# Bilinear query features of a token mixer: an elementwise multiply by corner weights, or matmuls with a constant weight table

## What was changed

The corner table lies on other axes: the 128 partitions now hold corner-row and column, that is 2 row corners x 2 column corners x 32 grid columns, and the free axes hold the 32 grid rows and the 64 channels. For each grid row one matmul takes the 128x64 corner values as its stationary operand and multiplies them with a constant 128x32 table, in which each grid column has its four weights. The result, 64 channels x 32 queries, lands in the PSUM bank `pB`; 16 grid rows make a half, and ScalarE copies each half to `qf`. The projection is then one matmul for each tile of 128 queries, on 64 partitions. GpSimd's multiply is gone, and the corners of image b+2 are loaded during image b.

```diff
-        corner_w = sb("corner_w", [P, 2, QUERIES])
+        lerp_w = sb("lerp_w", [P, GRID, GRID])
-        wqo = sb("wqo", [P, NW])
+        wqo = sb("wqo", [CH, NW])
-        qc = sb("qc", [P, 2, QUERIES])
+        qc = sb("qc", [P, GRID, CH])
+        qf = sb("qf", [CH, QUERIES])
...
# SyncE
                if due(2 * b):
-                    sp.wait_ge(qo_ready, 2 * b)
+                    sp.wait_ge(lerp_full, 2 * b)
...
+            def body(b, par, nxt, nxt2):
+                if nxt2:
+                    load_corners(b + 2)
...
# GpSimd
-            def weight_corners(b):
-                pool.wait_ge(qc_in, 16 * (b + 1))
-                nc.gpsimd.tensor_tensor(qc[:], qc[:], corner_w[:], ALU.mult).then_inc(qc_weighted, 1)
...
-            def body(b, par, nxt):
-                if nxt:
-                    weight_corners(b + 1)
-
+            def body(b, par, nxt, nxt2):
                 pool.wait_ge(idx_ready, b + 1)
...
# TensorE
+            def lerp(b, half):
+
+                if half == 0:
+                    pe.wait_ge(qc_in, 16 * (b + 1))
+                    if due((b - 3) * CHUNKS + 2):
+                        pe.wait_ge(mix_read, (b - 3) * CHUNKS + 2)
+                else:
+                    pe.wait_ge(qf_ready, 2 * b + 1)
+                for j in range(GRID // 2):
+                    y = half * GRID // 2 + j
+                    mm = nc.tensor.matmul(pB[0:CH, j * GRID:(j + 1) * GRID], qc[:, y, :], lerp_w[:, y, :],
+                                          start=True, stop=True)
+                mm.then_inc(lerp_full, 1)
+
             def queries(b, half):
 
+                pe.wait_ge(qf_ready, 2 * b + half + 1)
                 if half == 0:
-                    pe.wait_ge(qc_weighted, b + 1)
...
                     t = 4 * half + j
-                    for x in range(2):
-                        mm = nc.tensor.matmul(pA[:, j * NW:(j + 1) * NW], qc[:, x, t * P:(t + 1) * P], wqo[:],
-                                              start=(x == 0), stop=(x == 1))
+                    mm = nc.tensor.matmul(pA[:, j * NW:(j + 1) * NW], qf[:, t * P:(t + 1) * P], wqo[:],
+                                          start=True, stop=True)
...
# turn_x3, the next to use pB, waits for qf_ready when there is a next image
...
             def before(b, t, nxt, nxt2):
...
                 if t == 0:
+                    if nxt:
+                        lerp(b + 1, 1)
...
# at the end of slot 7's before, ahead of the projection of the next tile
+                    if nxt2:
+                        lerp(b + 2, 0)
...
# TensorE's start
+                lerp(0, 0)
+                lerp(0, 1)
                 queries(0, 0)
                 queries(0, 1)
...
                 turn_samples(1, 1)
+                lerp(1, 0)
...
# ScalarE
+            def move_features(b, half):
+                act.wait_ge(lerp_full, 2 * b + half + 1)
+                if due(2 * b):
+                    act.wait_ge(pA_full, 4 * (b - 1) + half + 1)
+                at = half * QUERIES // 2
+                nc.scalar.activation(qf[:, at:at + QUERIES // 2], pB[0:CH, :], ACT.Copy).then_inc(qf_ready, 1)
...
                 if t == 0:
+                    if nxt:
+                        move_features(b + 1, 1)
...
+                if t == 7 and nxt2:
+                    move_features(b + 2, 0)
```

More of the change, by code:

```diff
@@ L166, in build @@
         sel = sb("sel", [P, PAIRS, P])
-        SAMPLING_CONSTS = [(corner_w, wtab), (wqo, wqo_in), (bo1, bo1_in), (lng, lng_in), (lnb, lnb_in),
+        SAMPLING_CONSTS = [(lerp_w, wtab), (wqo, wqo_in), (bo1, bo1_in), (lng, lng_in), (lnb, lnb_in),
                            (bo2, bo2_in), (ref_pix, reftab), (ident, ident_in), (wo2, wo2_in), (wkv, wkv_in)]
@@ L253, in build @@
         qc_in = sem("qc_in")
-        qc_weighted = sem("qc_weighted")
+        lerp_full = sem("lerp_full")
+        qf_ready = sem("qf_ready")
         pA_full = sem("pA_full")
@@ L329, in schedule @@
             for b in range(4):
-                body(b, b % 2, True)
+                body(b, b % 2, True, True)
             with eng.Fori(0, (BATCH - 6) // 2) as i:
[L333 to L336, removed]
+                body(2 * i + 4, 0, True, True)
+                body(2 * i + 5, 1, True, True)
+            body(BATCH - 2, 0, True, False)
+            body(BATCH - 1, 1, False, False)
             tail()
@@ L344, in load_corners @@
                 if due(2 * b):
-                    sp.wait_ge(qo_ready, 2 * b)
-                sp.dma_start(qc[:], qcorn[bass.ds(b, 1)].rearrange("o p x q -> p (o x) q")).then_inc(qc_in, 16)
+                    sp.wait_ge(lerp_full, 2 * b)
+                sp.dma_start(qc[:], qcorn[bass.ds(b, 1)].rearrange("o p y c -> p (o y) c")).then_inc(qc_in, 16)
             def load_text(b, par):
@@ L371, in start @@
                     sp.dma_start(dst[:], src).then_inc(consts_in, 16)
+                load_corners(1)
                 sp.wait_ge(cleared, 2)
-            def body(b, par, nxt):
-                if nxt:
-                    load_corners(b + 1)
+            def body(b, par, nxt, nxt2):
+                if nxt2:
+                    load_corners(b + 2)
                 load_text(b, par)
@@ L426, in body @@
                         ).then_inc(gather_in[t], 16)
-            schedule(pool, start, body, lambda: None)
+            schedule(pool, lambda: None, body, lambda: None)
         @block.tensor
@@ L541, in mix, with turn_x3 @@
                     mm.then_inc(mix_full, 1)
-            def turn_x3(f, c):
+            def turn_x3(f, c, nxt):
                 pe.wait_ge(x2n_ready, f * TOKT + CT * (c + 1))
@@ L546, in turn_x3 @@
                     pe.wait_ge(x3_ready, f * CHUNKS + c)
+                elif nxt:
+                    pe.wait_ge(qf_ready, 2 * (f + 3) + 2)
                 for j in range(CT):
@@ L609, in experts_down, with before @@
                 mm.then_inc(full_of(*use), 1)
-            def before(b, t, nxt):
+            def before(b, t, nxt, nxt2):
                 M, E, R = active("mixer", b), active("experts", b), active("rest", b)
@@ L622, in before @@
                     if E:
-                        turn_x3(f, 0)
+                        turn_x3(f, 0, nxt)
                     if R:
@@ L626, in before @@
                     if E:
-                        turn_x3(f, 1)
+                        turn_x3(f, 1, nxt)
                 if t == 2:
@@ L672, in after @@
                     if E:
-                        turn_x3(f, 2)
+                        turn_x3(f, 2, nxt)
                         for c in range(CHUNKS):
@@ L718, in start, with body @@
                 turn_samples(1, 1)
+                lerp(1, 0)
                 pe.wait_ge(consts_in, 16 * len(CONSTS))
-            def body(b, par, nxt):
+            def body(b, par, nxt, nxt2):
                 for t in range(TILES):
-                    before(b, t, nxt)
+                    before(b, t, nxt, nxt2)
                     if nxt or t < TILES - 1:
@@ L735, in tail @@
                     for t in range(TILES):
-                        before(b, t, False)
+                        before(b, t, False, False)
                         after(b, t, False)
@@ L854, in before, with after @@
                     move_gates(f, 0)
-            def after(b, par, t, nxt):
+            def after(b, par, t, nxt, nxt2):
                 M, E, R = active("mixer", b), active("experts", b), active("rest", b)
@@ L897, in after @@
                     expert_relus(f, 1, 1)
+                if t == 7 and nxt2:
+                    move_features(b + 2, 0)
             def start():
+                move_features(0, 0)
+                move_features(0, 1)
                 queries_out(0, 0)
@@ L907, in start, with body @@
                 move_samples(1, 1)
+                move_features(1, 0)
                 act.wait_ge(consts_in, 16 * len(CONSTS))
-            def body(b, par, nxt):
+            def body(b, par, nxt, nxt2):
                 for t in range(TILES):
@@ L913, in body @@
                     exponential(TILES * b + t)
-                    after(b, par, t, nxt)
+                    after(b, par, t, nxt, nxt2)
                     if t < TILES - 3:
@@ L925, in tail @@
                         before(b, b % 2, t, False)
-                        after(b, b % 2, t, False)
+                        after(b, b % 2, t, False, False)
             schedule(act, start, body, tail)
@@ L1454, in _constants @@
     axis = np.stack([1.0 - hi, hi])
-    w = axis[:, None, :, None] * axis[None, :, None, :]
-    wtab = np.repeat(w.reshape(2, 2, QUERIES), CH, axis=0).astype(np.float32)
+    wtab = np.zeros((2, 2, GRID, GRID, GRID), np.float32)
+    for yc in range(2):
+        for xc in range(2):
+            for gx in range(GRID):
+                wtab[yc, xc, gx, :, gx] = axis[yc] * axis[xc, gx]
     gy, gx = np.meshgrid(_REF_COORD, _REF_COORD, indexing="ij")
@@ L1464, in _constants @@
     return {
-        "wtab": wtab,
```

(9 more changed lines are left out.)

## The program it belongs to

```python
q_feat = bilinear_sample(feature_map, ref[:, :, None, :])[:, :, 0]   # 1024 queries x 64 channels
queries = q_feat @ W_q.T
h = gelu(layer_norm(q_feat @ W_o1 + b_o1, ln_g, ln_b))
off = (h @ W_o2 + b_o2).reshape(B, Nq, NHEAD, 2) * OFFSET_SCALE
sampling_points = ref[:, :, None, :] + off * scale
sampled = bilinear_sample(feature_map, sampling_points)              # 8 points a query
# keys and values of the 8 points, softmax over them: an attention output for each query;
# then 77 text tokens are appended, and a state-space mixer and a mixture of experts follow
```

## The kernel as it stood

| | before |
|---|---|
| median of 3 runs | 1776.95 us (1775.62 to 1779.73) |
| span of the profiled execution | 1778.6 us |
| TensorE busy | 1399.7 us (79%) |
| VectorE busy | 1389.3 us (78%) |
| ScalarE busy | 715.5 us (40%) |
| GpSimd busy | 1274.9 us (72%) |
| chain that ended last, by engine | GpSimd 53%, issue 20%, TensorE 14%, VectorE 9%, ScalarE 2%, DMA 1% |
| idle time of GpSimd ahead of the gathers | 330.3 us, of which 308.5 us are issue |

### Its profile

The page is one execution under the profiler, slowest core; times in us unless marked ns, Lnnn a source line. Parts: engine busy times, 40 slices in busy tenths (PEclk is TensorE's granted clock), DMA queues, the critical chain, the costliest instruction groups (busy, mean ns, idle before and its releaser), DMA issues.

```text
span 1778.6 us, 28736 instructions
## 1 busy us (share of the span) xinstructions
PE 1399.7 (79%) x8672; PEld 1116.0 (63%) x8672; DVE 1389.3 (78%) x3746; ACT 715.5 (40%) x1937; POOL 1274.9 (72%) x1052
## 2 busy tenths in 40 slices
PE   1343676888888888888887888887878888889897
PEld 1343565766767676766766676665757676767574
DVE  4376878879798888979798888979698898987422
ACT  0212224353453525353453535353353535353532
POOL 4788887877787788877777788877777787874000
PEclk9966778999999999999899999999899999999999
DMA  3332323233333423233332423333332323231000
GB/s 113 106 105 80 113 81 114 82 96 103 97 106 91 122 81 112 84 98 101 100 100 86 123 79 100 96 100 100 99 107 81 120 81 102 84 100 52 5 5 9
DMA packets 75336, 160.71 MB, mean 90 GB/s; under 512 B 38688, under 2 KB 40224, under 8 KB 72992
## 3 DMA queue, kind: packets, MB, share of 16 engines
q0 software_dynamic: 49152, 134.28, 25.6%
q1 hardware_dynamic: 26016, 24.39, 4.5%
HBM read 154.09 MB, written 4.51 MB: 89 GB/s over the span
## 4 chain that ended last, share of the span: by engine, by line
POOL 53%; issue 20%; PE 14%; DVE 9%; ACT 2%; DMA 1%; DVEq 0%; POOLq 0%; SPq 0%; ACTq 0%
POOL G L423 52%; DVE g L1110 2%; PE pA L449 2%; PE ring L606 2%; PE ring L585 2%; PE ring L581 2%; PE ring L594 2%; POOL qc L406 2%; PE kv L481 1%; DMA G<-in_fm_rows,idx 1%; PE pA L536 1%; DVE av L1140 1%; DVE states L1211 1%; ACT G L775 1%; PE ring L608 1%
## 5 line engine op out<-in xcount | busy, mean ns | idle before, releaser
L423 POOL DMA_INDIRECT G<-in_fm_rows,idx x1024 | 1195.2, 1167 | 330.3 <-issue 308.5
L481 PE MATMUL kv<-wkv,sT 128*128 128x128 f32 x2048 | 295.4, 304 | 174.2 <-DVE prodv L1133 166.0
L481 PEld LDWEIGHTS kv<-wkv,sT 128*128 128x128 f32 x2048 | 272.9, 214 | 211.2 <-DVE prodv L1133 123.8
L1098 DVE TENSOR_TENSOR G<-G,w 128x1536 f32<-128x1536 f32 (+1 forms) x128 | 250.2, 1955 | 84.9 <-DMA G<-in_fm_rows,idx 84.7
L775 ACT ACTIVATE G<-G,w 128x64 f32<-128x64 f32 x640 | 161.5, 335 | 348.4 <-DMA G<-in_fm_rows,idx 343.9
L829 ACT ACTIVATE a<-ring,b 128x384 f32<-128x384 f32 x288 | 163.9, 579 | 155.8 <-PE ring L585 100.3
L581 PE MATMUL ring<-X,w 128*128 128x384 f32 x288 | 132.8, 562 | 76.0 <-ACT a L829 43.2
L1110 DVE TENSOR_TENSOR g<-G 128x1024 f32<-128x1024 f32 x128 | 172.6, 1348 | 0.7 <-ACT G L775 0.7
L766 ACT ACTIVATE sT<-tbank 128x512 f32<-128x512 f32 x256 | 136.7, 584 | 62.5 <-PE tbank L470 62.4
L470 PE MATMUL tbank<-ident,g 128*128 128x128 f32 x1024 | 139.0, 281 | 21.0 <-DVE g L1110 21.0
L470 PEld LDWEIGHTS tbank<-ident,g 128*128 128x128 f32 x1024 | 123.3, 148 | 35.2 <-DVE g L1110 21.9
(11 more groups left out here) (134 smaller groups left out, 2210.3 us busy)
## 6 DMA issues: line engine op xcount, KB each, us to landing
qc<-in_qcorn SPq DMA_DIRECT2D x16, 1024.0 KB, 5.0
G<-in_fm_rows,idx POOLq DMA_INDIRECT x1024
out<-fin SPq DMA_DIRECT2D x32, 96.0 KB, 2.2
corner_w<-in_wtab SPq DMA_DIRECT2D x1, 1024.0 KB, 6.9
out<-fin SPq DMA_DIRECT2D x16, 64.0 KB
w<-in_w_in SPq DMA_DIRECT2D x2, 192.0 KB, 2.5
H<-in_txt SPq DMA_DIRECT2D x16, 19.2 KB
out<-fin SPq DMA_DIRECT2D x16, 19.2 KB
```

What stands on the lines that cost most here:

```text
L423: nc.gpsimd.indirect_dma_start(out=G[:, t, k * 4 * CH:(k + 1) * 4 * CH], out_offset=None, in_=fm_rows, in_offset=bass.IndirectOffsetOnAxis ...
L481: mm = nc.tensor.matmul(kv[:, k, :], sT[t % 2][:, k, :], wkv[:], start=True, stop=True)
L1098: V.tensor_tensor(view, view, w4[par][:, t, at:].unsqueeze(2).to_broadcast([P, 4 * POINTS - at, CH]), ALU.mult).then_inc(g_weighted, 1)
```

## A guess before measuring

GpSimd's gathers and multiply set the pace, 98 to 99 us a batch, the VectorE-TensorE-ScalarE loop just behind. About 3.2 us a batch, 48 us, less some 5 us of start left 43 to 45 us: 1732 us, between 1708 and 1755 us.

## Measured

Faster: a run takes 3.7% less time than it did.

| | before | after |
|---|---|---|
| median of 4 runs each, side by side | 1778.34 us | 1712.70 us (1710.14 to 1717.48) |
| ratio to before, 95% interval | | 0.9631 (0.9609 to 0.9654) |
| span of the profiled execution | 1778.6 us | 1712.7 us |
| TensorE busy | 1399.7 us | 1417.2 us |
| VectorE busy | 1389.3 us | 1320.5 us |

What follows compares the result with a forecast made beforehand.

Steps and rivals of the forecast that it cites:

- The direction: Whole kernel: faster by over 0.2% with chance 0.90, within 0.2% 0.03, slower by over 0.2% 0.07.
- a second harm: VectorE's neighbour sum beside GpSimd's multiply takes 5.44 us, delaying the index write; without the multiply about 4.1 us shorter.
- What TensorE would take back: 32 small matmuls a batch, less 8 saved, add at most 6.6 us of TensorE; 1 to 1.5 us taken back.
- the steady part: Batch after batch, past the start: about 3.2 us a batch gained after what is taken back, 48 us in all.
- The start: Before the first gather: 32 matmuls and two copies in line replace 4.5 us of multiply, some 5 us longer.
- The removed gap: GpSimd's multiply between two batches' gathers: 4.1 to 4.7 us gained each, 62 to 70 us over 15 if nothing else bound.
- What comes back: Small matmuls in the loop through VectorE, TensorE and ScalarE: 1 to 1.5 us a batch lost again.

## Afterwards

### Why the prediction was right, and where its terms were off

**The direction and the main cause: right.** The forecast was 1732 us, between 1708 and 1755 us, because GpSimd's queue of gathers hardly ever stood still and the multiply stood in it; 1712.7 us lies near the lower edge. The main cause of the gain is GpSimd's time: the multiply stood between the gathers of one image and the next. The 15 gaps between the gathers of two images shrank from 79.4 us to 11.3 us. With GpSimd alone held for each image, by waiting on two spare gathers, and VectorE left alone, the kernel took 1766.3 us, 53.6 us more than after the change; that hold makes 14 us more of gaps than the multiplies alone did, so by estimate their share is about 43 us. With a multiply of the old length put back on a spare tile it took 1775.8 us beside 1780.5 us for the kernel before.

**VectorE's stall beside the multiply: seen, but smaller than it looks.** The prediction counted a second harm: beside a multiply VectorE's neighbour sum took 5.44 us in place of its usual 1.2 us, and the index write stood behind it. Such a stall stood beside every multiply, 4.2 to 5 us long beside 14 of the 16 and shorter beside two, and the change took 68.8 us off VectorE's busy time. But with VectorE held 3.9 us an image directly behind the index write, where 9 of the 14 stalls lay, the kernel took 1710.3 us, as much as without. Held directly ahead of the write it took 1747.3 us, 2.1 us an image more than after the change, beside a start that is 3.7 us longer. Only 5 of the 14 stalls lay there, so some 10 us of the gain can be put to it, by estimate; in the kernel before the five gaps with late indices are 13.2 us longer than five others. GpSimd's time and this stall are not two sums to be added: a run with only the one gives 53.6 us, and most of the other falls into VectorE's waits for gathers, which fell from 83.2 to 40.4 us when VectorE was held behind the write.

**What TensorE would take back: the term that was mis-sized.** The prediction took 32 small matmuls an image, less 8 saved, at no more than 0.276 us each, that is at most 6.6 us of TensorE; it found that much of this would fit into TensorE's waits, and took 1 to 1.5 us an image back. The bound was too high. The rows of the small matmuls in the kernel after (weight load, then matmul, ns min/median/max; the trace has two records for each of the 512), and one group of 16 in its timeline:

```profile
L438 PEld LDWEIGHTS pB<-lerp_w,qc x1024: 132/138/231, 9.0 to 1406.6; 128*64 128x64 f32 x171
L438 PE MATMUL pB<-lerp_w,qc x1024: 222/223/316, 9.0 to 1406.6; 128*64 128x32 f32 x171
...
531.54 2.05 PE L438 MATMUL pB<-lerp_w,qc 128*64 128x32 f32 x32
```

A record lasts 0.223 us, but the next starts 0.058 us after it, so a group of 16 matmuls takes 2.05 us. All small matmuls kept TensorE busy for 76.0 us and the projections for 44.7 us, against 78.7 us for the projections before: 42 us more, 2.6 us an image. Little of that reached the time. With one wide matmul in place of each 16, which works out all 16 grid rows of a half from the corners of one, half of the small matmuls' time went, 2.4 us an image, and the steady part became only 0.33 us an image shorter. By doubling, an estimate, all of them cost about 0.7 us an image. From the first gather to the end of the last one the time fell by 57.7 us, 3.8 us an image, where 3.2 us was forecast.

**What was really given back: not foreseen.** The gaps became 68.1 us shorter, but the time from the first gather to the end of the last only 57.7 us. The rest went into the gathers: the 1024 of them took 10.1 us longer, 1205.3 us against 1195.2 us. A gather usually takes 0.95 us, and those that take longer than 1.1 us, 224 of 1024, all overlap one of VectorE's two large instructions on `G`, the weighting (126) or else the sum (98). Why the gathers took longer is not shown. More of them did not get long: before it was 226. Part of it may be spread: the run with the wide matmuls has the same gaps, 11.3 us, and 1200.5 us of gathers.

**The start: wrong in sign.** The prediction compared 4.5 us of multiply with 32 matmuls and two copies and came to 5 us more. The first gather starts 5.8 us earlier. Up to the query features it is no longer than before: from the landing of the constants to the first VectorE instruction on the features it took 14.6 us before and 14.4 us after, since the projection needs half the matmuls, and the constants landed 1.3 us earlier. What it missed is that in the old start the multiply of the *second* image fell into the index chain of the first. The timeline of the kernel before:

```profile
29.71 4.49 POOL L406 TENSOR_TENSOR qc<-qc,corner_w 128x2048 f32<-128x2048 f32 x1 [14.93 <-DMA qc<-in_qcorn]
29.72 4.63 DVE L1024 TENSOR_TENSOR o<-o,lnb 128x128 f32<-128x128 f32 x1
...
41.69 1.12 POOL L423 DMA_INDIRECT G<-in_fm_rows,idx  x1 [7.48 <-DVE idx L1078]
```

And of the kernel after:

```profile
28.29 0.29 DVE L1052 TENSOR_TENSOR o<-o,lnb 128x128 f32<-128x128 f32 x1
...
35.92 1.09 POOL L415 DMA_INDIRECT G<-in_fm_rows,idx  x1 [28.05 <-DVE idx L1106]
```

The same instruction takes 4.63 us and then 0.29 us: 4.3 us of the 5.8 us. The prediction knew this stall from the steady part and did not look for it in the start, where VectorE had no wait for gathers to absorb it. In the run with a multiply of the old length put back, the first multiply ran at 9.8 us, before the index chain, and the first gather started at 36.2 us.

**The sum.** Forecast: 48 us in the steady part less 5 us of start, 43 to 45 us. Measured: 57.7 us, plus 5.8 us of start, plus 2.4 us in the stretch behind the last gather, which lies between 151 and 155 us in all eight traces of this study and is taken as spread. The removed gap was sized well: 62 to 70 us if nothing else bound, 68.1 us measured. What comes back was sized too high, 15 to 22 us against 10 us, and it was put down to the matmuls, while the rows show it in longer gathers; the start had the wrong sign. All these misses lay on the same side, and the range was just wide enough to hold them.

### What to carry to other kernels

Where one engine's queue runs without a break for nearly the whole kernel, an instruction that sits in it was worth most of its own length here (with GpSimd alone held, 68.7 us more of gaps made the kernel 53.6 us slower), even if the engine is busy only 72% by the page: another 20% of the chain here is issue between its gathers. Price work that is moved to another engine by what a whole group of it takes, not by one record times the count, and then by that engine's waits: 32 matmuls of 0.223 us took 4 to 5 us an image in place of 7, and most of that was hidden. A stall found once between two engines should be looked for at each instance of the pair, above all in the start, and weighed by whether the stalled engine had a wait further on to pay from.

### What the runs showed of the hardware

Beside GpSimd's multiply with both inputs in SBUF, some VectorE instructions stood still until it ended, and others ran as if it were not there. A sum of 1.2 us with two SBUF inputs started 0.17 us after the multiply and ended 1.08 us after the multiply's end, and small instructions of 0.2 to 0.3 us ended 0.04 to 0.15 us after it. But beside the multiply of the kernel before that starts at 231.24, two reduces, with one SBUF input, and a scan, which reads PSUM too, took their usual 0.66, 0.25 and 0.90 us; only the small `shifted` behind them, with two SBUF inputs, waited:

```profile
231.24 4.54 POOL L406 TENSOR_TENSOR qc<-qc,corner_w 128x2048 f32<-128x2048 f32 x1
...
231.73 0.90 DVE L1211 TENSOR_TENSOR_SCAN states<-decay,states,ring 128x333 f32<-128x333 f32 x1
232.55 0.25 DVE L1124 TENSOR_REDUCE smax<-scores 128x8 f32<-128x64 f32 x1
232.83 3.04 DVE L1128 TENSOR_TENSOR shifted<-scores,smax 128x64 f32<-128x64 f32 x1
```

The Trainium skill, page "SBUF — State Buffer", section "Who interferes with whom", states that GpSimd's read and write port are a pair that it shares with VectorE, that a VectorE instruction with two SBUF inputs contends with a GpSimd instruction that reads SBUF, and that one in a two-port mode blocks or is blocked for the whole instruction, by who issued first. The traces agree as to the full wait, with 4.88 us for a 128x9 instruction that takes 0.30 us without the multiply; they do not settle who came first, since by the record that one starts 0.31 us ahead of the multiply.

The other way round, all 224 long gathers in the kernel after overlap VectorE's weighting or sum of `G`, both with two SBUF inputs, and take up to 3.07 us in place of 0.95 us, while of the 48 gathers that met only reduces of the spare tile, in the run that held VectorE behind the index write, none took over 1.1 us. In that run gaps rose by 30 us and gathers fell by 28 us, with 206 long gathers in place of 224: time that GpSimd waited for indices nearly cancelled against shorter gathers. That they are one contention in two forms is not shown.

GpSimd's multiply of 128x2048 floats took 4.52 us with two different inputs and 3.61 us with the same tile as both. The Trainium skill, page "GPSIMD Engine Reference", section 3.1, gives 4497 ns for an add of that size, and the trace agrees for two inputs.
